# Row sums of the attention's last unit: from VectorE's adds to products of TensorE, and the other units' sums moved inside their step

## The diff under test

In the last unit GpSimd adds up key tiles 0, 1, 2 and 4 of a half, and TensorE sums tiles 3, 5, 6 and 7 one by one, each right behind its weighted product, into a bank of its own for each half. VectorE adds nothing there and splits the FFN's weights from step 1. In the other units the burst of the row sums stands right behind the weighted product of the same step, before the scores of heads 2 and 3, and ScalarE copies the sums before its exponential of head 2.

```diff
-BY_PE, BY_DVE_LAST = (6, 7), (1, 3, 5, 7)
-BY_POOL, BY_POOL_LAST = (tuple(kt for kt in range(KT) if kt not in d) for d in (BY_PE, BY_DVE_LAST))
+BY_PE, BY_PE_LAST = (6, 7), (3, 5, 6, 7)
+BY_POOL, BY_POOL_LAST = (tuple(kt for kt in range(KT) if kt not in d) for d in (BY_PE, BY_PE_LAST))
...
-    return SUSES * u + HG * s + h + (1 if first or s > SUM1 + 1 else 0) + (1 if s > SUM0 + 1 else 0)
+    return SUSES * u + HG * s + h + (1 if first or (s, h) > (SUM1 + 1, 1) else 0) + (1 if (s, h) > (SUM0 + 1, 3 if is_last(u) else 1) else 0)
...
-    return SUSES * u + HG * (SUM0 + 2) + 1 if h == 0 else SUSES * (u + 1) + (0 if is_last(u) else HG * (SUM1 + 2))
+    return SUSES * u + HG * (SUM0 + 1) + (5 if is_last(u) else 3) if h == 0 else SUSES * (u + 1) + (0 if is_last(u) else HG * (SUM1 + 1) + 2)
...
-def added_last(h, kt):
-
-    return h * (len(BY_DVE_LAST) - 1) + max(1, BY_DVE_LAST.index(kt))
+def summed_last(h, kt):
+
+    return h * len(BY_PE_LAST) + BY_PE_LAST.index(kt) + 1
...
-        acc_d = sb("a_acc_d", [P, HG, QH])
...
-            return pe_s[:, sum_use(LAST if is_last(u) else 1, h) % SBANKS]
+            return pe_s[:, h if is_last(u) else sum_use(1, h) % SBANKS]
...
-                    if is_last(old_u) and old_kt in BY_DVE_LAST:
-                        act.wait_ge(dadd_done, added_last(old_h, old_kt))
+                    if is_last(old_u) and old_kt in BY_PE_LAST:
+                        act.wait_ge(tile_summed, summed_last(old_h, old_kt))
                     elif not is_last(old_u) and old_kt in BY_PE:
                         act.wait_ge(s_done, sum_use(old_u, old_h))
...
                         if h == 1 and s == KT:
                             outputs(u, 0)
-                    if s == SUM1 + 1 and exists(u - 1):
-                        sums(u - 1, 1)
-                    if s == SUM0 + 1:
-                        sums(u, 0)
+                        if h == 1 and s == SUM1 + 1 and exists(u - 1):
+                            sums(u - 1, 1)
+                        if h == (3 if is_last(u) else 1) and s == SUM0 + 1:
+                            sums(u, 0)
...
-            def add_last(u, r, h, kt, head):
-
-                n = BY_DVE_LAST.index(kt) - 1
-                if head == 0:
-                    dve.wait_ge(s_taken, score_use(u, KT * h + kt, HG - 1))
-                    if n:
-                        dve.wait_ge(dadd_done, added_last(h, kt) - 1)
-                    elif h:
-                        dve.wait_ge(s_done, sum_use(u, 0))
-                before = acc_d if n else probs[:, (ESTEPS * r + KT * h + BY_DVE_LAST[0]) % SLOTS]
-                last = nc.vector.tensor_add(acc_d[:, head], before[:, head], probs[:, (ESTEPS * r + KT * h + kt) % SLOTS, head])
-                if head == HG - 1:
-                    last.then_inc(dadd_done, 1)
...
-                    if is_last(u) and kt in BY_DVE_LAST[1:]:
-                        for head in range(HG):
-                            add_last(u, r, h, kt, head)
                     for offset, m in late:
                         mx.reduce_tile(dve, u + offset, (r + offset) % RING, m)
                     if s == SUM1 + 7 and exists(u - 1):
                         reciprocals(u - 1)
-                    if is_last(u) and s == KT:
+                    if is_last(u) and s == 1:
...
+            def sum_tile_last(r, s):
+
+                half, kt = s // KT, s % KT
+                if kt in BY_PE_LAST:
+                    for head in range(HG):
+                        last = nc.tensor.matmul(sum_bank(LAST, half)[head * DH:(head + 1) * DH, :], ones[:, :],
+                                                probs[:, (ESTEPS * r + s) % SLOTS, head],
+                                                start=kt == BY_PE_LAST[0], stop=False)
+                    last.then_inc(tile_summed, 1)
+
             def sums(u, r, h):
 
                 pd = sum_bank(u, h)
-                pe.wait_ge(s_taken, sum_use(u, h) - SBANKS)
-                if is_last(u):
-                    pe.wait_ge(dadd_done, added_last(h, BY_DVE_LAST[-1]))
-                    alone = [acc_d]
-                else:
-                    alone = [probs[:, (ESTEPS * r + KT * h + kt) % SLOTS] for kt in BY_PE]
+                if not is_last(u):
+                    pe.wait_ge(s_taken, sum_use(u, h) - SBANKS)
+                alone = [] if is_last(u) else [probs[:, (ESTEPS * r + KT * h + kt) % SLOTS] for kt in BY_PE]
                 for n, tile in enumerate(alone):
                     for head in range(HG):
                         nc.tensor.matmul(pd[head * DH:(head + 1) * DH, :], ones[:, :], tile[:, head],
@@ -1024,22 +1012,22 @@
                     next_scores(0)
                     maxima(early)
                     next_scores(1)
-                    if is_last(u):
-                        next_scores(2)
-                        next_scores(3)
+                    if not is_last(u):
                         weighted(u, r, s)
-                    else:
-                        weighted(u, r, s)
-                        next_scores(2)
+                    if s == SUM1 and exists(u - 1):
+                        sums(u - 1, (r - 1) % RING, 1)
+                    if s == SUM0 and not is_last(u):
+                        sums(u, r, 0)
+                    next_scores(2)
                     if s == ROWS and exists(u + 1):
                         mx.transpose_rows(pe, u + 1, (r + 1) % RING, ident)
                     maxima(late)
-                    if not is_last(u):
-                        next_scores(3)
-                    if s == SUM1 and exists(u - 1):
-                        sums(u - 1, (r - 1) % RING, 1)
-                    if s == SUM0:
-                        sums(u, r, 0)
+                    next_scores(3)
+                    if is_last(u):
+                        weighted(u, r, s)
+                        sum_tile_last(r, s)
+                        if s == SUM0:
+                            sums(u, r, 0)
```

More of the change, by code:

```diff
@@ L734, in stage_attention @@
         padd_done = sem("a_padd_done")
-        dadd_done = sem("a_dadd_done")
+        tile_summed = sem("a_tile_summed")
         po_taken = sem("a_po_taken")
@@ L938, in unit @@
                 for s in range(ESTEPS):
-                    h, kt = s // KT, s % KT
                     early, late = maxima_tiles(u, s)
```

## The computation

```python
x = x + layernorm(attention(layernorm(x)))      # 16 heads of 32, softmax over 1024 keys, four 512x512 projections
x = x + layernorm(ffn(layernorm(x)))            # x @ W.T plus a gated low-rank part: 2 of 8 experts, rank 16

# attention, for one batch and head
scores = (q @ k.T) / 32 ** 0.5
probs = softmax(scores)                         # exp(...) / sum of exp(...) over the keys
out = probs @ v
```

## The kernel as it stood

| what | us |
|---|---|
| median of 3 runs | 1507.36 (1507.12 to 1508.1) |
| the profiled execution | 1507.88, span 1506.1 |
| busy TensorE (matmul) | 1448.3 (96%) |
| busy VectorE | 999.7 (66%) |
| busy GpSimd | 930.4 (62%) |
| busy ScalarE | 804.5 (53%) |
| GpSimd's adds to `acc_p`, 156 of them | 4.6 each |
| row sums `a_s<-a_probs,a_ones` by TensorE | 57.7 |

### One profiled run, no edit

How to read it: one execution, slowest core, us unless ns; L and a number is a source line. 1 busy time by engine, 2 the same in 40 slices (tenths; PEclk the granted TensorE clock), 3 DMA queues, 4 the chain that set the end, 5 groups by cost and what they waited for, 6 DMA issues and landing times. The chain is left out here.

```text
span 1506.1 us, 24393 instructions
## 1 busy us (share of the span) xinstructions
PE 1448.3 (96%) x7552; PEld 885.8 (59%) x7552; DVE 999.7 (66%) x1617; ACT 804.5 (53%) x1448; POOL 930.4 (62%) x386
## 2 busy tenths in 40 slices
PE   6999999989999999999999999999999769999996
PEld 5887888854444444444444444444443248888885
DVE  5534433867776767767767767677674957887874
ACT  5323222125666666666767666666667624444442
POOL 0000000027878788788788787887887627888883
PEclk9999999989999999999999999999999979999998
DMA  7476444750413413422431440440402223444430
GB/s 274 174 201 240 174 174 147 203 155 23 108 37 87 113 47 71 113 60 57 113 77 40 114 93 31 107 106 18 107 9 85 75 57 100 137 123 131 130 107 36
DMA packets 116330, 160.07 MB, mean 106 GB/s; under 512 B 15236, under 2 KB 66052, under 8 KB 116228
## 3 DMA queue, kind: packets, MB, share of 16 engines
q1 hardware_dynamic: 116232, 158.79, 37.9%
HBM read 98.92 MB, written 59.24 MB: 105 GB/s over the span
## 5 line engine op out<-in xcount | busy, mean ns | idle before, releaser
L607 DVE TENSOR_REDUCE m_nmax<-m_pm 128x1 f32<-128x1024 f32 x512 | 605.7, 1219 | 242.5 <-PE m_pm L592 240.4
L884 ACT ACTIVATE a_probs<-a_s 128x512 f32<-128x512 f32 x960 | 530.1, 598 | 221.5 <-PE a_s L966 200.5
L862 POOL TENSOR_TENSOR a_acc_p<-a_acc_p,a_probs 128x2048 f32<-128x2048 f32 x124 | 570.3, 4599 | 13.9 <-ACT a_probs L884 2.6
L966 PE MATMUL a_s<-m_q,m_k 98*128 98x512 f32 x960 | 375.9, 428 | 6.3 <-DVE a_ones L955 4.3
L966 PEld LDWEIGHTS a_s<-m_q,m_k 98*128 98x128 f32 x960 | 181.0, 189 | 265.0 <-ACT a_probs L884 202.8
L592 PE MATMUL m_pm<-m_k,m_q 96*128 96x512 f32 x1024 | 325.0, 400 | 2.7 <-DVE m_nmax L607 2.7
L862 POOL TENSOR_TENSOR a_acc_p<-a_probs 128x2048 f32<-128x2048 f32 x32 | 147.7, 4615 | 231.0 <-ACT a_probs L884 231.0
L976 PE MATMUL a_o<-a_probs,a_vs 128*32 128x512 f32 x2048 | 274.5, 608 | 12.3 <-ACT a_probs L884 12.3
L592 PEld LDWEIGHTS m_pm<-m_k,m_q 96*128 96x128 f32 x1024 | 192.0, 190 | 42.3 <-DVE m_nmax L607 5.7
L241 POOL TENSOR_TENSOR q_rstd<-q_veps,q_mhalf 128x4 f32<-128x4 f32 x8 | 8.1, 1013 | 228.8 <-DVE q_veps L316 228.8
L77 PE MATMUL q_pp<-q_xT_hi,q_w_hi 128*128 128x512 f32 x256 | 104.0, 406 | 1.4 <-DVE q_xT_lo L324 1.4
(11 more groups left out here) (123 smaller groups left out, 1924.4 us busy)
## 6 DMA issues: line engine op xcount, KB each, us to landing
qk_hi<-q_o_hi SPq DMA_DIRECT2D x64, 256.0 KB, 2.3
qk_lo<-q_o_lo SPq DMA_DIRECT2D x64, 256.0 KB, 2.5
m_q<-qk_hi SPq DMA_DIRECT2D x32, 512.0 KB, 6.6
m_k<-qk_hi SPq DMA_DIRECT2D x32, 512.0 KB, 13.6
v_d<-q_o_v SPq DMA_DIRECT2D x32, 256.0 KB, 2.3
m_q<-qk_lo SPq DMA_DIRECT2D x16, 512.0 KB, 8.8
m_k<-qk_lo SPq DMA_DIRECT2D x16, 512.0 KB, 13.0
a_vs<-v_d SPq DMA_DIRECT2D x16, 512.0 KB, 15.0
```

Source lines behind the costliest of these rows:

```text
L607: self.nc.vector.tensor_reduce(self.nmax[:, r, m:m + 1], self.pm[:, m % 2], AX.X, ALU.max, negate=True).then_inc(self.taken[m % 2], 1)
L862: nc.gpsimd.tensor_tensor(acc_p[:, h], before, probs[:, (ESTEPS * r + s) % SLOTS], ALU.add).then_inc(padd_done, 1)
L884: nc.scalar.activation(probs[:, (ESTEPS * r + s) % SLOTS, h], score_bank(u, s, h), ACT.Exp, scale=SCALE).then_inc(s_taken, 1)
L966: nc.tensor.matmul(score_bank(u, s, h), mx.k[r][0:STACK, h, kt * P:(kt + 1) * P], mx.q[r][0:STACK, h, half * QH:(half + 1) * QH], start=Tr ...
```

## A guess before measuring

TensorE was taken to bound the attention stage up to the last unit. From 1507.4 us, 7 us for the bursts and 10.5 us for the last unit were taken off: 1490 us, range 1484 to 1499.

## On the chip

New time over old: 0.9867, so faster.

The kernel after takes 1486.97 us (median of 4 runs, 1486.44 to 1487.63) against 1507.24 us (4 runs) for the kernel before: 20.3 us less, a ratio of 0.9867 with a 95% interval of 0.9852 to 0.9881. The profiled execution took 1486.85 us, with a span of 1485.0 us.

A forecast was written before the change was run, and what follows sets the result against it.

The forecast's parts named there:

- The burst: Up to the last unit: sums right behind the weighted product give back 0.25 us in each of 29 bursts, 7 us.
- The copy of the sums in mid-step: Steps with sums: ScalarE's copy delays the third exponential by under 0.1 us, less than the slack of the product behind.
- The way to slower that it named: Copy holds score banks, 29 bursts lose 0.5 us each, last unit gains at most 5 us: about 1517 us; slower: 0.03.
- The last unit, as a whole: Last unit: the copy of the last sums comes 10 to 11 us earlier, near 1203; 10.5 us taken in the sum.
- The wait: Last unit: ScalarE's stall of 11.09 us for VectorE's add goes.
- The tail: End of the last unit: without the halved clock, sums after the last product take about 2 us instead of 4.5.
- The price of the tiles: Last unit: eight added tiles of sums, 0.87 us each; after slack, seven or eight cost about 0.75 us each, 6 us.
- Whose fault the wait was: Last unit: ScalarE stood 11.09 us waiting for VectorE's add, which was behind the weights' split.
- it would end near 1199 us: Last unit: GpSimd, with three adds a half of about 4.6 us, ends near 1199 us, just in time.

## Looking back

### Why the prediction was right

**The outcome and its cause.** The kernel went from 1507.24 to 1486.97 us. Two causes add up. The burst of the row sums no longer stands apart from the weighted product in 29 steps: with only that changed the kernel took 1498.93 us, 7.7 us less than the kernel before when the two were timed together (1506.63), and in the trace of the full change the last unit starts 9.27 us earlier. And in the last unit VectorE's adds, on which ScalarE and then TensorE waited, are gone: with only the last unit changed it took 1494.7 us, 11.9 us less. 1490 us was predicted, with a range of 1484 to 1499. The causes were named rightly; the sum of the last unit was not worked out from its own terms, and there the time came out near by luck.

**The burst.** The prediction said that a burst of sums standing by itself costs TensorE time beyond its products, and that 0.25 us would come back in each of 29, 7 us. The mechanism was right, and the term was too small: the step with sums went from 5.95 to 5.62 us, 0.33 us each, and 9.3 us by the start of the last unit. With one score product put between the weighted product and the burst, the step was 5.96 us and the kernel took 1497.31 us, 10.3 us more than with the two touching. So it is the change from score products to products of the other kind and back that costs, 0.09 us on entry and about 0.22 us on exit.

What in the kind costs isn't settled, since two things change together: the tiles (128 columns for the scores, 32 for the sums) and the type of the inputs (fp32r for the scores, plain float32 for the sums). The Trainium skill, TensorEngine Tiling (Array Packing), section Key Properties, says that changing the tiling mode, and not merely the tile, drains TensorE. The trace agrees in so far as there is a cost at each change, about 0.3 us there and back. But a part of it also shows where the tiles stay 128 by 128 and only the kind of product changes. In the last stage of the kernel after a plain float32 transpose (L1484) stands among fp32r products that follow one another every 0.23 us, and the first product behind it holds the next one for 0.32 us (1302.54 to 1302.86), as the first score behind a burst does:

```profile
1302.19 0.60 PE L1484 MATMUL m_pm<-identity,f_xn 128*128 128x128 f32 x4
1302.54 0.48 PE L77 MATMUL f_pf<-s_w_hi,s_xT_hi 128*128 128x512 f32 x1
1302.86 0.39 PE L77 MATMUL f_pf<-s_w_lo,s_xT_hi 128*128 128x512 f32 x1
1303.09 0.39 PE L77 MATMUL f_pf<-s_w_hi,s_xT_lo 128*128 128x512 f32 x1
```

No run changed one of the two without the other.

**The copy of the sums in mid-step.** The prediction said that it would delay ScalarE's work by under 0.1 us, within the slack. In the trace nothing was lost by it: plain steps stayed at 3.06 us, and the step behind the sums was 3.07. The way to slower that it named, 0.5 us lost at each burst, did not come.

**The last unit, as a whole.** The prediction said that the copy of the last sums would come 10 to 11 us earlier within the unit, and took 10.5. Measured: 45.49 us in place of 56.40, 10.91 us less. But the terms that it gave don't add up to 10.5. It had the wait of 11.09 us gone, 2.5 us won on the sums at the end and 0.87 us by a tile less in mid-unit, against 6 us for new tiles: 8.5 us. Some 2 us of the forecast had no term, and the measured 10.91 is near it because several sizes were off. From the starts of the weighted products, before and after:

| part of the last unit | predicted | measured |
|---|---|---|
| TensorE's stand before the last weighted product | -11.09 | -11.77 |
| new tiles of sums in the unit | +6 | +5.13 |
| VectorE's tile in mid-unit gone | -0.87 | -0.86 |
| from the last weighted product to the copy | -2.5 | -3.73 |
| the burst at step 2, now standing alone | nothing | +0.30 |
| sum | -8.5 | -10.9 |

The last line but one: unit 14's second burst of sums falls into the last unit's step 2. There the change moved it off the weighted product, so it pays the entry and exit that the other 29 save; with the bursts left as before and only the last unit changed, the two touch and the unit is 45.17 us and not 45.49.

**The wait.** The 11.09 us in which ScalarE waited for VectorE's add went, as said. TensorE gained a little more than that: it goes from the last weighted product but one to the last in 1.74 us, of which 0.86 us is a new tile of sums, where it took 12.65 (1194.32 to 1206.97).

**The tail.** The prediction said that the sums behind the last product would take about 2 us in place of 4.5, without the halved clock. They did, or a little better: from ScalarE's copy of the outputs to its copy of the sums it was 4.55 us (1208.97 to 1213.52) and is 1.71 (1191.63 to 1193.34). But two things were left out. The last weighted product itself ran at the lower clock too, and TensorE stood 1.22 us for VectorE's last adds. From the last weighted product's start to the copy it took 6.55 us before (1206.97 to 1213.52) and 2.82 after (1190.52 to 1193.34): three tiles at 1.67 us and not 0.86 are 2.4 us, the stand is 1.2.

**The price of the tiles.** The prediction took seven or eight tiles at 0.75 us each, since some slack would absorb a part of 0.87. The slack is not spread like that. In five steps the tile cost 0.85 us in full: a step went from 2.13 to 2.98 us, because a plain step needs 2.12 us of TensorE itself, four score products, a change of kind and a weighted product, which ScalarE's unbroken work of 2.13 us had hidden. One more, behind the last scores, cost 0.86. One, at the turn of the halves, cost nothing (3.19 us with and without it). The eighth takes the place of VectorE's tile in the tail. Six paid tiles make 5.13 us and not 6.

**Whose fault the wait was.** The prediction said that the add stood behind the weights' split. That is half of it. With the adds kept and the split put behind them the kernel took 1500.82 us: ScalarE's wait fell to 1.29 us, but TensorE waited 6.21 us for the last adds. With the split put ahead of all adds it took 1510.76 us, with a wait of 9.63 us in the first half and one of 9.26 us at the end. Neither order removes both; with the adds off VectorE both are gone. Behind this lies how VectorE and GpSimd meet: eight adds of 128x512 took 5.10 us where GpSimd had finished, 0.64 us each, and four took 7.93 us where it was adding. The Trainium skill, SBUF — State Buffer, section SBUF: two separate sides, says that a VectorE operation with two SBUF inputs and a GpSimd operation that reads SBUF take a shared port pair as an exclusive lock, for the whole instruction. The trace agrees: an add of VectorE that began 0.28 us behind one of GpSimd took 5.08 us and ended behind it (last section).

**GpSimd.** The prediction said that it would end near 1199 us, by the time scale of before, just in time. It ended at 1189.05 us, which is 1198.3 on that scale, 3.2 us before its sum was multiplied. Two of its adds took 11.97 us together beside the split and not 9.2, early in the unit where nothing waited for them.

**The split at step 1.** The change's words name it as a part. With the split written at step 8 in the changed kernel the time was 1486.85 us and the order of the instructions in the last unit the same. It has no share in the result.

**What stays open.** The two parts by themselves make 19.6 us and together 20.3; that gap lies within what the timings resolve. The span behind the last copy is 0.9 us shorter after (1485.0 - 1193.34 = 291.7 us against 1506.1 - 1213.52 = 292.6); no run was made for it. Whether tile shape or input type makes the cost of a change on TensorE is open, and so is what the thirtieth burst would give, 0.3 us by the traces, if it touched a weighted product too.

### What to carry to other kernels

A short burst of products of another kind (tile shape and input type) cost TensorE an entry and an exit beyond its own pace, 0.3 us here, so put it next to products of its kind, and check each place where the order of the steps differs: one burst in thirty lost the contact here. Look for it by the start-to-start times around the burst, not by busy shares, since TensorE counts as busy throughout. An engine that is idle on average can still hold a ring of slots when a long independent job stands ahead of its adds: ask both what stands in its queue and with whom its operations share a port. Add up the terms of a forecast before trusting its total: here they made 8.5 us where 10.5 was written and 10.9 measured. Before a source line is credited with an effect, see whether its instructions moved at all: a step number in the source is a time only where something waits.

### What the runs showed of the hardware

An add of VectorE that started while a GpSimd add was running ended only behind it. The order of time of the kernel with the split behind the adds, the second half of its last unit; the first of the two GpSimd adds began at 1189.69 us:

```profile
1189.97 5.08 DVE L928 TENSOR_TENSOR a_acc_d<-a_probs 128x512 f32<-128x512 f32 x1
1194.65 4.78 POOL L862 TENSOR_TENSOR a_acc_p<-a_acc_p,a_probs 128x2048 f32<-128x2048 f32 x1
```

One add of 128x512 took 5.08 us, eight times its 0.64 us, and ended at 1195.05 us; the GpSimd add that ran beside it had made way for the next one at 1194.65. A small cast was held the same way: the cast of 128x544 took 4.82 us with the split ahead of the adds, while GpSimd was adding, and 0.44 us with the split behind them, when it had finished.

A unit that ended at full clock did not give the next stage a faster start. In the kernel after TensorE ran at full clock up to the last sums, stood 4.12 us and then started its first twelve or so projection products 0.43 us apart, until 1202.6 us, and 0.23 us apart from there; in the kernel before, where the clock had already halved in the unit, TensorE also stood 4.12 us, and the same products were 0.43 us apart for as long (1217.57 to 1222.9 us). Only the last weighted product and the sums inside the unit gained from the clock.
